# Start of the expert stage and the gate in a decoder layer: the slot table's load ahead of all others, weights behind it on one queue, sums cleared by ScalarE, two banks for the gate's transposes

**Profile.** How to read it: one execution, slowest core, us unless ns; L and a number is a source line. 1 busy time by engine, 2 the same in 40 slices (tenths; PEclk the granted TensorE clock), 3 DMA queues, 4 the chain that set the end, 5 groups by cost and what they waited for, 6 DMA issues and landing times. The chain is left out here.

```text
span 3108.7 us, 41598 instructions
## 1 busy us (share of the span) xinstructions
PE 2907.8 (94%) x15224; PEld 1723.7 (55%) x15224; DVE 2079.6 (67%) x3794; ACT 1608.4 (52%) x2998; POOL 1738.8 (56%) x747
## 2 busy tenths in 40 slices
PE   8999799999999999999999999979969997999577
PEld 5888455555555555555555555437845553777433
DVE  4332587777777777777777777635638896677423
ACT  2222066666676666667676776733216674222211
POOL 0000178989898989898989898830020101334366
PEclk9999599999999999999999999989979998999789
DMA  7544835465566565665655656356665563333451
GB/s 228 184 173 152 217 80 119 96 141 129 118 137 130 119 136 113 133 133 113 140 127 120 131 114 145 79 136 199 191 154 142 142 161 114 138 135 109 150 181 41
DMA packets 179536, 427.52 MB, mean 138 GB/s; under 512 B 30189, under 2 KB 51598, under 8 KB 156236
## 3 DMA queue, kind: packets, MB, share of 16 engines
q1 hardware_dynamic: 153158, 275.92, 30.7%
q0 software_dynamic: 24288, 145.27, 22.6%
q10 hardware_dynamic: 1888, 3.67, 0.3%
HBM read 180.69 MB, written 118.79 MB: 96 GB/s over the span
## 5 line engine op out<-in xcount | busy, mean ns | idle before, releaser
L825 DVE TENSOR_REDUCE part_max<-ps_s 128x1 f32<-128x512 f32 x2048 | 1270.6, 683 | 369.2 <-PE ps_s L713 369.1
L925 ACT ACTIVATE probs<-ps_st 128x512 f32<-128x512 f32 x2048 | 1057.9, 602 | 491.5 <-PE ps_st L732 481.9
L660 POOL TENSOR_TENSOR added<-added,probs 128x2048 f32<-128x2048 f32 x251 | 1168.3, 4654 | 72.0 <-ACT probs L925 48.8
L732 PE MATMUL ps_st<-q_stack,k_stack 98*128 98x512 f32 x2048 | 864.7, 425 | 10.4 <-ACT probs L925 9.1
L713 PE MATMUL ps_s<-k_stack,q_stack 96*128 96x512 f32 x2048 | 826.5, 410 | 16.8 <-DMA k_stack<-k_lo 16.8
L732 PEld LDWEIGHTS ps_st<-q_stack,k_stack 98*128 98x128 f32 x2048 | 386.6, 189 | 518.8 <-ACT probs L925 369.3
L743 PE MATMUL ps_pv<-probs,v_sb 128*32 128x512 f32 x4096 | 546.6, 606 | 0.0
L713 PEld LDWEIGHTS ps_s<-k_stack,q_stack 96*128 96x128 f32 x2048 | 396.1, 194 | 111.5 <-DVE part_max L825 30.9
L668 POOL DMA_DIRECT2D probs<-probs x128 | 110.8, 866 | 181.2 <-PE ps_pv L743 176.7
L743 PEld LDWEIGHTS ps_pv<-probs,v_sb 128*32 128x32 f32 x4096 | 80.7, 108 | 162.8 <-ACT probs L925 136.5
L660 POOL TENSOR_TENSOR added<-probs 128x2048 f32<-128x2048 f32 x32 | 146.7, 4583 | 10.4 <-ACT probs L925 10.2
(11 more groups left out here) (286 smaller groups left out, 3543.4 us busy)
## 6 DMA issues: line engine op xcount, KB each, us to landing
probs<-probs POOLq DMA_DIRECT2D x128, 1024.0 KB, 7.1
q_stack<-q_hi SPq DMA_DIRECT2D x64, 256.0 KB, 6.1
k_stack<-k_hi SPq DMA_DIRECT2D x64, 256.0 KB, 5.7
xq_stack<-q_parts SPq DMA_DIRECT2D x32, 512.0 KB, 5.0
q_parts<-k_stack SPq DMA_DIRECT2D x60, 256.0 KB, 3.9
x_in<-in_x_rows SPq DMA_DIRECT2D x8, 1024.0 KB, 8.2
q_hi<-qk_h_out SPq DMA_DIRECT2D x8, 1024.0 KB
q_lo<-qk_l_out SPq DMA_DIRECT2D x8, 1024.0 KB, 6.2
```

The lines of the kernel that those rows point to most:

```text
L660: pool.tensor_tensor(added[:, w % 2], left, probs[:, k % RING], ALU.add).then_inc(added_up, 1)
L732: pe.matmul(ps_st[:, n % BANKS], k_stack[0:TOP, w // BPB, j, k * P:(k + 1) * P], q_stack[:, w % 4, j], start=True, stop=True).then_inc(ite ...
L825: dve.tensor_reduce(part_max[:, s:s + 1], ps_s[:, (w * SLOTS + s) % BANKS], AX.X, ALU.max)\
L925: act.activation(probs[:, k % RING, j], ps_st[:, n % BANKS], ACT.Exp, scale=SCALE).then_inc(item_used, 1)
```

**Timings so far.**

| what | us |
|---|---|
| median of 3 runs (lowest, highest) | 3115.16 (3112.65, 3118.74) |
| the profiled execution's own time | 3110.86 |
| its span | 3108.7 |
| PE busy in the span | 2907.8 (94%) |
| first DMA issue of the last stage | 2938.4 |
| slot table landed | 2952.58 |
| first matmul work of the last stage | 2959.63 |

**Reference program.**

```python
shared_scores = sigmoid(x_moe @ sg_w.T + sg_b)
expert_scores = sigmoid(x_moe @ eg_w.T + eg_b)
top1_idx = argmax(expert_scores + exp_bias, axis=-1)
top1_score = take_along_axis(expert_scores, top1_idx[:, None], axis=-1)
weights = softmax(concatenate([shared_scores, top1_score], axis=-1), axis=-1)
...
z = _ln(silu(h1) * h2, sel_ln_g, sel_ln_b)           # of the chosen expert
final_out = shared_out.at[index_b, index_t].set(shared_moe_out + expert_moe_out)
```

**Modification.** In the last stage the sync queue now loads the slot table first, then the five small tensors, and starts on the weights of all eight experts once the table is down. ScalarE clears `acc` in three parts by copying a zero tile, VectorE clears only `h_in` and, later, `shared_in`. GpSimd issues three row gathers instead of two ahead of the others. In the gate, the transposes alternate between the two banks of `ps_t`, and a one-column sigmoid stands ahead of the `z_high` copies.

```diff
--- before.py
+++ after.py
@@ -1709,6 +1709,7 @@
         best, first_best = sb("best", [P, MT]), sb("first_best", [P, MT])
         one_hot, picked = sb("one_hot", [P, MT, E]), sb("picked", [P, MT, E])
         top_score = sb("top_score", [P, MT])
+        table_out = sb("table_out", [P, 1])
         before_sb, ones_sb = sb("before_sb", [P, P]), sb("r_ones", [P, P])
         sums = [sb(f"r_sums{n}", [P, 4 + MT, E]) for n in range(4)]
         tile_sums = [sb(f"r_tile_sums{n}", [P, 4 + E]) for n in range(3)] + [tile_sums_end]
@@ -1764,6 +1765,7 @@
             body(NBLK // 2 - 1, 0, False)
             body(NBLK // 2 - 1, 1, True)
 
+        table_in = sem("table_in")
         idx_loaded, route_loaded, blanked, route_consts, idx_done, route_cleared = (
             sem(n) for n in ("idx_loaded", "route_loaded", "blanked", "route_consts", "idx_done", "route_cleared"))
         h_gathered = [sem(f"h_gathered{m}") for m in range(MT)]
@@ -2157,7 +2159,10 @@
                         act.wait_ge(ht_in_psum, m + 1)
                         if m >= 2:
                             act.wait_ge(logits_in_psum, m - 1)
-                        act.activation(ht[:, m % 2], ps_p[:, 0].rearrange("p (c t) -> p c t", t=P), ACT.Copy).then_inc(ht_copied, 1)
+                        act.activation(ht[:, m % 2], ps_t[:, m % 2], ACT.Copy).then_inc(ht_copied, 1)
+
+                    act.wait_ge(consts, 3)
+                    act.activation(table_out[:], minus_half[:, 0:1], ACT.Sigmoid).then_inc(table_in, 1)
                     z_high(i, u, 0)
                     z_high(i, u, 1)
                     act.wait_ge(biased_logits, 1)
@@ -2278,13 +2283,14 @@
                 def last_body(i, u):
 
                     pe.wait_ge(resid_done, NBLK * TPB)
+                    pe.wait_ge(xt_low, NBLK * TPB)
                     pe.wait_ge(route_loaded, 5 * 16)
                     for m in range(MT):
                         pe.wait_ge(h_gathered[m], 16)
-                        if m:
-                            pe.wait_ge(ht_copied, m)
+                        if m >= 2:
+                            pe.wait_ge(ht_copied, m - 1)
                         for c in range(DC):
-                            mm = pe.transpose(ps_p[:, 0, c * P:(c + 1) * P], h_sel[:, m, c * P:(c + 1) * P], ident[:])
+                            mm = pe.transpose(ps_t[:, m % 2, c], h_sel[:, m, c * P:(c + 1) * P], ident[:])
                         mm.then_inc(ht_in_psum, 1)
                         if m:
                             logits_of(m - 1)
@@ -2356,7 +2362,7 @@
 
         BIAS_ROWS = 32 + E
         chosen, chosen_all = sb("chosen", [P, TILES]), sb("chosen_all", [BIAS_ROWS, TILES, P], F32R)
-        slots = sb("slots", [P, TILES, 4])
+        slots, zero = sb("slots", [P, TILES, 4]), sb("f_zero", [P, 5])
         acc = sb("acc", [P, TILES, D])
         h_in = sb("h_in", [P, RING, D])
         shared_in = sb("shared_in", [P, 2, D])
@@ -2389,8 +2395,8 @@
                              "lessened", "acc_done", "scattered"))
         bias_high, bias_low = sem("bias_high"), sem("bias_low")
         stats_seen = sem("stats_seen")
+        acc_cleared = sem("acc_cleared")
         SMALL = 3
-        BY_ACT = 2
 
         def load_weights(engine, e):
             engine.dma_start(w12[:, e], w12_t[e].rearrange("(c p) n -> p c n", p=P)).then_inc(w_loaded[e], 16)
@@ -2400,14 +2406,15 @@
 
             @block.sync
             def _(sp):
+                sp.wait_ge(table_scattered, 16 * MT)
+                sp.dma_start(slots[:], slot_table.rearrange("(j p) c -> p j c", p=P)).then_inc(slots_loaded, 16)
+                sp.dma_start(ramps[:], ramp).then_inc(ramps_loaded, 16)
                 sp.dma_start(bias_raw[:], bias).then_inc(small_loaded, 16)
-                sp.dma_start(ramps[:], ramp).then_inc(ramps_loaded, 16)
                 sp.dma_start(ident[:], eye).then_inc(ident_loaded, 16)
                 sp.dma_start(gamma_all[:], gamma.partition_broadcast(P)).then_inc(small_loaded, 16)
                 sp.dma_start(beta_all[:], beta.partition_broadcast(P)).then_inc(small_loaded, 16)
-                sp.wait_ge(table_scattered, 16 * MT)
-                sp.dma_start(slots[:], slot_table.rearrange("(j p) c -> p j c", p=P)).then_inc(slots_loaded, 16)
-                for e in range(BY_ACT, E):
+                sp.wait_ge(slots_loaded, 16)
+                for e in range(E):
                     load_weights(sp, e)
 
             @block.gpsimd
@@ -2440,18 +2447,21 @@
                     pool.indirect_dma_start(out_rows, rows_of(s), acc[:, s], None,
                                             bounds_check=B * S - 1, oob_is_err=False).then_inc(scattered, 16)
 
+                pool.memset(zero[:], 0.0).then_inc(consts, 1)
+                pool.wait_ge(consts, 1)
                 pool.memset(minus_half[:], -0.5).then_inc(consts, 1)
-                pool.wait_ge(consts, 1)
+                pool.wait_ge(consts, 2)
                 pool.memset(bias_rows[:].bitcast(F32), 0.0).then_inc(consts, 1)
-                pool.wait_ge(consts, 2)
+                pool.wait_ge(consts, 3)
                 pool.wait_ge(cleared, 1)
                 pool.wait_ge(slots_loaded, 16)
                 gather_tile(0)
                 gather_tile(1)
-                pool.wait_ge(cleared, 3)
+                gather_tile(2)
+                pool.wait_ge(cleared, 2)
                 gather_shared(0)
+                pool.wait_ge(acc_cleared, 3)
                 gather_out(0)
-                gather_tile(2)
                 gather_out(1)
                 gather_out(2)
                 gather_shared(1)
@@ -2485,8 +2495,6 @@
             @block.vector
             def _(dve):
                 dve.memset(h_in[:], 0.0).then_inc(cleared, 1)
-                dve.memset(shared_in[:], 0.0).then_inc(cleared, 1)
-                dve.memset(acc[:], 0.0).then_inc(cleared, 1)
                 dve.wait_ge(ramps_loaded, 16)
                 dve.tensor_tensor(past[:], tiles_ramp[:, 0:TILES].unsqueeze(2).to_broadcast([P, TILES, E]),
                                   tile_ends.unsqueeze(1).to_broadcast([P, TILES, E]), ALU.is_ge).then_inc(chosen_done, 1)
@@ -2503,6 +2511,7 @@
                 dve.wait_ge(bias_high, 1)
                 dve.tensor_tensor(bias_rows[32:32 + E], bias_raw[:], bias_rows[0:E].bitcast(F32), ALU.subtract)\
                    .then_inc(bias_low, 1)
+                dve.memset(shared_in[:], 0.0).then_inc(cleared, 1)
                 dve.wait_ge(slots_loaded, 16)
 
                 for s in STEPS:
@@ -2535,11 +2544,17 @@
 
             @block.scalar
             def _(act):
-                for e in range(BY_ACT):
-                    load_weights(act, e)
+                def clear_sums(n):
+
+                    act.wait_ge(consts, 1)
+                    act.activation(acc[:, 5 * n:5 * n + 5], zero[:].unsqueeze(2).to_broadcast([P, 5, D]), ACT.Copy).then_inc(acc_cleared, 1)
+
+                for n in range(2):
+                    clear_sums(n)
                 act.wait_ge(small_loaded, 16 * SMALL)
-                act.wait_ge(consts, 2)
+                act.wait_ge(consts, 3)
                 act.activation(bias_rows[0:E], bias_raw[:], ACT.Copy).then_inc(bias_high, 1)
+                clear_sums(2)
 
                 def tile_in(s):
                     if s < TILES:
```

**After the run.** Run time stayed within half a per cent, down by 0.26%.

The kernel now takes 3107.64 us (median of 8 runs, 3104.17 to 3111.98); the kernel before, run again beside it, 3115.59 us. The ratio is 0.9974, 95% interval 0.9963 to 0.9985: 8 us, or 0.26%, faster.

The account below looks back on a forecast made before the run. Latency, not a busy engine, was taken to bound the kernel where the change acts. 8.6 + 1 + 0.8 - 1.5, about 9 us off 3115.2, gave 3106 us, expected between 3100 and 3113.

Parts of the forecast that it names:

- An early table, 8.6 us off the chain: Start of the last stage: the slot table, issued 2.54 us earlier on an empty queue, lands near 2944 instead of 2952.6.
- Gathers free of the weights, 1 us gained: Last stage: the first tiles' row gathers start ahead of the weights, not within them, gaining about 1 us more.
- Clearing by ScalarE costs nothing: Last stage: clearing by ScalarE, the ramp and the biases end before the first tile's rows arrive, at no cost.
- 1.5 us given back by later weights: Last stage: weights start some 5 us later, so gathers of tiles 3 and 4 and first up projections meet traffic longer.
- The gate, 0.8 us from two banks: Gate: only one wait of TensorE on the copy shows, 0.78 us; two banks give 0.8 us.
- The sigmoid's table ahead, nothing: Gate: moving the sigmoid's 1.28 us table load gives close to nothing, as the shared expert's down projection runs beside it.
- Slower by late weights: Last stage: first expert's weights arrive well after the rows, later loads queue, steps stretch beyond the gain: 3123 us; slower 0.04.

**Why the prediction was right.**

The prediction was 3106 us, 9 us faster; measured were 3107.64 us and 8 us (ratio 0.9974, 0.9963 to 0.9985). The main step, the earlier table, was right. The term for the gathers had the wrong sign, that for the gate is not borne out by the traces, and the errors partly cancel.

**The main cause.** The last stage starts with a chain: slot table, gather of the first rows, transposes, with TensorE idle. The table landed 14.2 us after the stage's first issue, behind five small loads and beside 3 MB of weights, and now lands after 3.1; the first transposes start at 11.9 us instead of 21.2 and the first up projection at 14.6 instead of 23.4. With the edits of the last stage alone the kernel took 3108.9 us, ratio 0.9978, so most of the gain sits there.

How much each of its edits brings is less clear. With only the table's load moved to the front the ratio was 0.9989 (0.9979 to 1.0000), and in its one trace the last up projection started 136.8 us after the first issue, as early as in the full change (137.0; before 145.9 and 143.7 in two traces). With all the edits except that the weights are issued at once, it was 0.9977 (0.9967 to 0.9987): holding them back is not shown to bring anything. With the table first and the weights behind it but VectorE still clearing, it was 0.9999 (0.9989 to 1.0009): the table landed at 3.2 us, but GpSimd's first gather instruction took 7.75 us instead of 1.05, ending 1.06 us after VectorE's memset, and the first transposes came at 16.6 us. So with a table that early the edits that take the clear off its way are needed. These are the clear of `acc` by ScalarE, the later clear of `shared_in` and the order of the gathers; they were not tried one by one.

**An early table, 8.6 us off the chain.** Right in kind, too small: 11.0 us. The load took 3.1 us on an empty queue, where 5.5 was estimated from a 16.5 KB load that had taken 4.6. Moving the table to the front alone brought it to 8.4 us after the first issue, holding the weights back alone to 7.0: place and traffic each cost about half.

**Gathers free of the weights, 1 us gained.** Wrong. The weights' first issue came 0.9 us ahead of the first gather's, and from the gather's instruction to the first transposes it was 7.9 us, where it was 6.1 before; the 5.87 us that the prediction took for this gather was the second tile's. This cost 1.7 us and took back most of what the quicker table gave; from first issue to the first transposes the gain is 9.3 us, where 9.6 was the sum of these two terms. That the weights caused it is not shown: in the 3 us from the gather's instruction on, the DMA engines were busy 0.39 of the time here and all the time (1.05) before.

**Clearing by ScalarE costs nothing.** True, but it missed what the move can be for. The prediction saw no link between VectorE's clear and GpSimd's gather, because in the kernel before the clear was over at 2949.24, 3.3 us before the table landed. An earlier table meets it: in two kernels the gather's instruction then ended only 1.06 us after the memset. In a third, with only the table's load moved, it ran inside the memset in 1.06 us; what makes the difference stays open.

**1.5 us given back by later weights.** Right in kind, too small. The first up projection starts 8.8 us earlier and is itself 1.4 us faster to the second (6.2 against 7.6). Then the wait for the fourth tile's rows is 0.6 us longer (16.2 against 15.6), and the third up projection runs mostly at half clock (5.85 us against 3.64), 9.7 us to the next against 7.4, 2.3 us. Of the 9.3 us gained at the first transposes 7.2 are left at the fourth up projection (53.9 to 46.7), so 2.1 were given back. 8.8 + 1.4 - 0.6 - 2.3 gives 7.3. Against the same stage in a second trace, of the kernel with the gate's edits alone, 7.0 are left.

**The gate, 0.8 us from two banks.** The wait of 0.78 us did go, but its worth was mis-sized. TensorE instead waited 1.17 us for ScalarE's first copy (1.05 and 1.87 in two more kernels with two banks, 1.62 to 1.74 in four with one), and the granted clock was at half by the transposes of the fourth of eight tiles (1.09 us instead of 0.63), as in all kernels with one bank but the trace that the prediction was read from, where that came at the seventh. From the first transposes to the first scatter it was 31.2 to 31.75 us with two banks and 31.5 to 31.75 with one, and 27.46 in that trace. With the gate's edits alone the kernel took 3111.69 us, ratio 0.9990 (0.9981 to 0.9999), a gain of 0.3 to 5.9 us, for which the traces show no place: the means of the stretch, 31.4 us with two banks and 31.6 with one, are 0.2 us apart.

**The sigmoid's table ahead, nothing.** Right: from the transposes of `z` to the first scatter 12.45 us before, 12.44 after.

**Slower by late weights.** It did not happen. The first up projection starts 0.6 us after the transposes end, where it followed at once before, and this is the most that late weights can have cost there; with the last stage's edits alone the second load of expert 0 was issued at 2948.47 and landed 10.2 us later, at 2958.7, and that projection started at 2959.72. The steps did stretch, by the 0.6 and 2.3 us above, but by less than the start gained. The slow third projection was seen only where the table was first and the weights were held, in three kernels; with the weights issued at once it took 3.65 us.

The sum came out near 8 because an understated gain (11.0 us for 8.6) met a term of the wrong sign (the gathers, 1.7 us lost for 1 us gained) and a larger loss behind (2.1 for 1.5). That it came so close is partly luck.

**What to carry to other kernels.**

Where a stage starts with a small load that everything hangs on, put it first: removing the small loads ahead of it (5.8 us) or the bulk traffic beside it (7.2 us) each brought about twice what the load takes alone (3.1 us). Moving the one load gave as much at the end of the stage, in its one trace, as all edits together; by time it was 0.9989 against 0.9974, with intervals that overlap. Before moving a step earlier, look at what the other engines do at its new time: here, in two of three kernels that let them meet, a long VectorE memset held up the very instruction that was to start sooner. A single trace of a stretch with clock changes can be 4 us off (27.46 us against 31.5 to 31.75 of the same code); compare such a stretch in several kernels that share it.

**What the runs showed of the hardware.**

A VectorE memset of 128x7680 f32 (6.46 us) can hold up a GpSimd indirect DMA's instruction that meets it. The instruction took 7.75 and 4.01 us in two kernels instead of 1.05, and ended 1.06 us after the memset in both. In a third, with only the table's load moved to the front, it lay inside the memset (2951.22 to 2952.28, the memset until 2952.70) and took 1.06 us; why is open. A clear by ScalarE that the instruction met, in the full change, left it at 1.05 us.

The Trainium skill, "SBUF — State Buffer", section "Who interferes with whom", says that VectorE in a two-port mode and GpSimd exclude each other, the later one blocking fully, while ScalarE waits for nobody. The first two kernels agree with the blocking, the third does not; in the first of them GpSimd's row started 0.23 us before the memset's and yet GpSimd waited, unless the memset had begun in the 1.55 us of idle time ahead of its row. ScalarE's clears took 2.3 us a third beside GpSimd's instructions or not, in agreement. The same section of the Trainium skill counts a VectorE instruction with at most one SBUF input outside these modes as harmless to GpSimd, which would fit the third kernel and not the first two; whether this memset ran in a two-port mode no trace here shows.

The slot table, 30 KB in pieces of 16 bytes, took 2.9 to 3.2 us to land on an idle queue, 4.8 behind five small loads and 8.2 to 8.4 at the front of its queue with the weights issued at once, 3 MB of them on another queue.

After TensorE had waited for the fourth tile's rows, the granted clock stayed at 0.50 until 1.3 to 1.4 us before the end of the third up projection in the three kernels that had the table first and the weights held. In the five others it was back at 1.00 no later than 0.3 us after that projection's start. What makes the difference stays open.
